# Pair rows ordered field by field, and the second group's products moved to VectorE

## The edit

The rows of a chunk are ordered by field first and then by shift (`f * 4 + r`), where they were ordered by shift first (`r * 32 + f`). The patterns of the transfers follow, so that the outermost count is 32 or 128 where it was 3 or 4; the filter's rows are put in this order on the host and loaded in two transfers, with no memory to zero first. The far chunk takes 128 rows where it took 96, its low part in the upper 64. `xe` and the first copies have the new order too. The products of group 1, the far one among them, are made by VectorE ahead of its first period, and the chunks, the far parts and the relu of group 1 have other slots. Not shown: the same edits in the copies of ScalarE, the counts of the waits, and the far filter's split into two columns of chunks.

```diff
-            places, far, relu = [4, 6, 8, 13, 14], (9, 11), (15, 15, 17)
+            places, far, relu = [4, 6, 8, 10, 11], (6, 8), (13, 13, 14)
...
-        xe = sb("xe", [P, DIM, FIELDS])
+        xe = sb("xe", [P, PER_TILE, FIELDS, STEPS])
...
         def first_rows(shift, repeat):
...
-            return bass.AP(rows.tensor, rows.offset, [rows.ap[0], [1, STEPS], [repeat * DIM, SHIFTS], [DIM, FIELDS]])
+            return bass.AP(rows.tensor, rows.offset, [rows.ap[0], [1, STEPS], [DIM, FIELDS], [repeat * DIM, SHIFTS]])
...
-                    rows = x_rows[par, turn * FIELDS:(turn + 1) * FIELDS, :].rearrange("f (c b) -> c f b", b=P)
+                    rows = x_rows[par, turn * FIELDS:(turn + 1) * FIELDS, :].rearrange("f (c b) -> (f c) b", b=P)
                     sp.dma_start(rows, xt[:, par, :]).then_inc(x_rows_out, 16)
                 sp.wait_ge(x_rows_out, g * 2 * 16)
                 rows, fields = x_rows[par, :, :], [COLS, FIELDS]
-                sp.dma_start(x_here[:, par, :], bass.AP(rows.tensor, rows.offset, [[0, SHIFTS], fields, [1, COLS]]))\
+                sp.dma_start(x_here[:, par, :], bass.AP(rows.tensor, rows.offset, [fields, [0, SHIFTS], [1, COLS]]))\
                     .then_inc(x_here_in[par], 16)
                 for k in range(CHUNKS):
                     shift = ORDER[k] * SHIFTS
-                    outer = [0, 3] if ORDER[k] == FULL else [COLS, SHIFTS]
-                    there = bass.AP(rows.tensor, rows.offset + shift * COLS, [outer, fields, [1, COLS]])
+                    turns = [0 if ORDER[k] == FULL else COLS, SHIFTS]
+                    there = bass.AP(rows.tensor, rows.offset + shift * COLS, [fields, turns, [1, COLS]])
                     sp.dma_start(chunk(par, k), there).then_inc(x_there_in[par][k], 16)
...
-            sp.wait_ge(w0_zeroed, 1)
-            sp.dma_start(w0_sb[:, 0, 0:FULL, :],
-                         w0_a[0:ZCOLS, :].rearrange("(c p) n -> p c n", p=P)).then_inc(w0_in, 16)
...
+            for part, w0 in enumerate((w0_a, w0_b)):
+                sp.dma_start(w0_sb[:, part, :, :], w0.rearrange("(c p) n -> p c n", p=P)).then_inc(w0_in, 16)
...
-                pool.tensor_tensor(z_far[0:FAR_ROWS, par, :], x_here[0:FAR_ROWS, par, :], z_far[0:FAR_ROWS, par, :],
-                                   ALU.mult).then_inc(z_far_ready, 1)
+                pool.tensor_tensor(z_far[:, par, :], x_here[:, par, :], z_far[:, par, :], ALU.mult)\
+                    .then_inc(z_far_ready, 1)
...
-            for steps in (slice(STEPS, 2 * STEPS), slice(2 * STEPS, DIM)):
-                pool.tensor_copy(xe[:, steps, :], emb[:, 0, :, steps].rearrange("p f d -> p d f")).then_inc(xe_ready, 1)
+            for groups in (slice(1, 2), slice(2, PER_TILE)):
+                rows = emb[:, 0, :, :].rearrange("p f (g c) -> p g f c", c=STEPS)[:, groups, :, :]
+                pool.tensor_copy(xe[:, groups, :, :], rows).then_inc(xe_ready, 1)
...
-                    if g == 0 and c == 0:
-                        for i in range(FULL):
-                            if i == SPLIT.index(CHUNKS - 1):
-                                far_product(1)
-                            product(1, i)
...
-                rows = slice(2 * FIELDS, 3 * FIELDS)
+                rows = slice(HALF_ROWS, P)
                 dve.tensor_tensor(z_far_3[rows, :], z_far[rows, g % 2, :], z_far_3[rows, :].bitcast(F32), ALU.subtract)\
...
             add_sum1(0)
+            dve.wait_ge(x_here_in[1], landed(1))
+            for k in range(CHUNKS):
+                dve.wait_ge(x_there_in[1][k], landed(1))
+                dve.tensor_tensor(chunk(1, k), x_here[:, 1, :], chunk(1, k), ALU.mult)\
+                    .then_inc(first_z_far if ORDER[k] == FULL else first_z, 1)
...
-                pe.transpose(xt_ps[:, 0:P], xe[:, d:d + STEPS, :].rearrange("p d f -> p (d f)"), ident[:, :])\
+                pe.transpose(xt_ps[:, 0:P], xe[:, gt, :, :].rearrange("p f c -> p (f c)"), ident[:, :])\
```

More of the change, by code:

```diff
@@ L23 @@
 COLS = STEPS * P
-OFFSETS = FIELDS // 2 + 1
-PAIRS = FIELDS * (FIELDS // 2) + FIELDS // 2
 FULL = FIELDS * (FIELDS // 2) // P
@@ L29 @@
 SHIFTS = P // FIELDS
-FAR_ROWS = 3 * FIELDS
+HALF_ROWS = P // 2
 SPLIT = [k for k in range(CHUNKS) if ORDER[k] != FULL]
-ZCOLS = FULL * P
 BANKS = FIELDS * N2 // 512
@@ L123, in dlrm_tower @@
         w0_sb = z[:, 1, :, :].rearrange("p a (b n) -> p (a b) n", n=N1)\
-            .rearrange("p (w c) n -> p w c n", w=2)[:, :, 0:FULL + 1, :]
-        w0_sum = sb("w0_sum", [P, FULL + 1, N1])
+            .rearrange("p (w c) n -> p w c n", w=2)[:, :, 0:FULL + 2, :]
+        w0_sum = sb("w0_sum", [P, FULL + 2, N1])
         w0_far_3 = sb("w0_far_3", [P, N1], F32R)
+        w0_far_part = sb("w0_far_part", [P, 2, N1], F32R)
         w1_hi = sb("w1_hi", [P, FIELDS * N2], F32R)
@@ L186, in dlrm_tower @@
         gathered = sem("gathered")
-        w0_zeroed = sem("w0_zeroed")
         w0_summed = sem("w0_summed")
@@ L208, in dlrm_tower @@
         w0_far_hi_ready = sem("w0_far_hi_ready")
+        w0_far_low = sem("w0_far_low")
         w0_far_ready = sem("w0_far_ready")
@@ L251, in chunk @@
         def chunk(par, k):
-            return z_far[0:FAR_ROWS, par, :] if ORDER[k] == FULL else z[:, par, ORDER[k], :]
+            return z_far[:, par, :] if ORDER[k] == FULL else z[:, par, ORDER[k], :]
         def scalar_of(step, slot, j):
@@ L268, in first_rows @@
             rows = emb[:, 0, shift, 0:STEPS]
-            return bass.AP(rows.tensor, rows.offset, [rows.ap[0], [1, STEPS], [repeat * DIM, SHIFTS], [DIM, FIELDS]])
+            return bass.AP(rows.tensor, rows.offset, [rows.ap[0], [1, STEPS], [DIM, FIELDS], [repeat * DIM, SHIFTS]])
         def first_columns(kind):
-            return first_x[:, kind, :, :].rearrange("p c (r f) -> p c r f", f=FIELDS)
+            return first_x[:, kind, :, :].rearrange("p c (f r) -> p c f r", f=FIELDS)
         def run_of(step):
@@ L406, in copy_xe @@
                 act.wait_ge(xt_made, tile * PER_TILE - 1)
-                for steps in (slice(0, STEPS), slice(STEPS, DIM)):
-                    act.activation(xe[:, steps, :], emb[:, tile % 2, :, steps].rearrange("p f d -> p d f"), ACT.Copy)\
-                        .then_inc(xe_ready, 1)
+                for groups in (slice(0, 1), slice(1, PER_TILE)):
+                    rows = emb[:, tile % 2, :, :].rearrange("p f (g c) -> p g f c", c=STEPS)[:, groups, :, :]
+                    act.activation(xe[:, groups, :, :], rows, ACT.Copy).then_inc(xe_ready, 1)
             def copy_xt(g):
@@ L418, in far_high @@
             def far_high(g):
-                if g:
-                    act.wait_ge(z_far_ready, g)
+                if g > 1:
+                    act.wait_ge(z_far_ready, g - 1)
                 else:
-                    act.wait_ge(first_z_far, 1)
+                    act.wait_ge(first_z_far, g + 1)
                 if g:
                     act.wait_ge(chunk_done, (g - 1) * CHUNKS + ORDER.index(FULL) + 1)
-                act.activation(z_far_3[0:FAR_ROWS, :], z_far[0:FAR_ROWS, g % 2, :], ACT.Copy).then_inc(z_far_hi_ready, 1)
+                act.activation(z_far_3[:, :], z_far[:, g % 2, :], ACT.Copy).then_inc(z_far_hi_ready, 1)
             def relu_high(g):
@@ L479, in _ @@
             act.wait_ge(w0_summed, 1)
-            act.activation(w0_far_3[0:FAR_ROWS, :], w0_sum[0:FAR_ROWS, FULL, :], ACT.Copy).then_inc(w0_far_hi_ready, 1)
+            act.activation(w0_far_part[:, :, :], w0_sum[:, FULL:FULL + 2, :], ACT.Copy).then_inc(w0_far_hi_ready, 1)
             act.wait_ge(w1_in, 16)
@@ L638, in period @@
                         add_scaled(block, slot)
-            dve.memset(w0_sb[:, :, :, :], 0.0).then_inc(w0_zeroed, 1)
             dve.memset(wd_sb, 0.0).then_inc(mlp_zeroed, 1)
             dve.memset(dense_3[:, :, :, :], 0.0).then_inc(dense_3_zeroed, 1)
-            dve.wait_ge(w0_in, (3 + 2 * 3) * 16)
+            dve.wait_ge(w0_in, 2 * 16)
             dve.tensor_tensor(w0_sum[:, :, :], w0_sb[:, 0, :, :], w0_sb[:, 1, :, :], ALU.add).then_inc(w0_summed, 1)
             dve.wait_ge(w0_far_hi_ready, 1)
-            low_rows = slice(FIELDS, 2 * FIELDS)
-            dve.tensor_tensor(w0_far_3[low_rows, :], w0_sum[low_rows, FULL, :], w0_far_3[low_rows, :].bitcast(F32),
-                              ALU.subtract).then_inc(w0_far_ready, 1)
+            dve.tensor_tensor(w0_sum[:, FULL + 1, :], w0_sum[:, FULL + 1, :], w0_far_part[:, 1, :].bitcast(F32),
+                              ALU.subtract).then_inc(w0_far_low, 1)
+            dve.wait_ge(w0_far_low, 1)
+            dve.tensor_tensor(w0_far_3[:, :], w0_far_part[:, 0, :].bitcast(F32), w0_sum[:, FULL + 1, :], ALU.add)\
+                .then_inc(w0_far_ready, 1)
             dve.wait_ge(dense_3_zeroed, 1)
@@ L679, in _ @@
                 dve.wait_ge(first_t, 1 + 1 + ORDER[k])
-                rows, kind = slice(0, FAR_ROWS if ORDER[k] == FULL else P), 1 + ORDER[k]
```

(34 more changed lines are left out.)

## What the kernel has to compute

```python
e = jnp.stack([tbl_0[ids[:, 0]], ..., tbl_31[ids[:, 31]]], axis=1)      # 1024 x 32 x 32
x0 = prev = e
for W in (filter_0, filter_1):                                            # (1, 32*32, 128), (1, 32*128, 128)
    z = jnp.einsum('bhd,bmd->bhmd', x0, prev).reshape(b, h * m, d)
    cur = jax.nn.relu(jnp.einsum('bpd,pn->bnd', z, W[0]))
    prev = cur; outs.append(cur)
z = jnp.sum(jnp.concatenate(outs, axis=1), axis=-1)                       # 1024 x 256
h = jnp.maximum(jnp.concatenate([z, dense_ctx], axis=1) @ W_top1 + b_top1, 0.0)
h = jnp.maximum(h @ W_top2 + b_top2, 0.0)
y = h @ W_top3
```

## Baseline

| | us |
|---|---|
| median of 3 runs (1771.2 to 1772.6) | 1772.38 |
| the profiled execution | 1772.17 |
| its span | 1770.4 |
| TensorE matmul busy (96%) | 1703.8 |
| VectorE busy (87%) | 1547.5 |
| ScalarE busy (84%) | 1481.2 |
| GpSimd busy (77%) | 1365.0 |

### Its profile

How to read it: one execution, slowest core, us unless ns; L and a number is a source line. 1 busy time by engine, 2 the same in 40 slices (tenths; PEclk the granted TensorE clock), 3 DMA queues, 4 the chain that set the end, 5 groups by cost and what they waited for, 6 DMA issues and landing times.

```text
span 1770.4 us, 27152 instructions
## 1 busy us (share of the span) xinstructions
PE 1703.8 (96%) x6935; PEld 1286.5 (73%) x6935; DVE 1547.5 (87%) x4024; ACT 1481.2 (84%) x5364; POOL 1365.0 (77%) x1091
## 2 busy tenths in 40 slices
PE   0799999999999999999999999999999999999998
PEld 0577777777777777777777777777777777777776
DVE  2488898998999899998989989899898889989895
ACT  2588888888888888888988898888888888888885
POOL 7499967988688976889679886898768998666650
PEclk9999999999999999999999999999999999999999
DMA  4222211221121221122112211212212221211100
GB/s 102 75 72 63 65 72 60 64 76 60 60 75 61 63 72 67 59 71 73 57 66 76 61 62 72 67 59 73 69 60 66 75 58 64 73 59 59 71 1 1
DMA packets 78480, 113.18 MB, mean 64 GB/s; under 512 B 8802, under 2 KB 30626, under 8 KB 78323
## 3 DMA queue, kind: packets, MB, share of 16 engines
q1 hardware_dynamic: 70131, 107.23, 17.0%
q0 software_dynamic: 8192, 4.21, 2.3%
HBM read 103.16 MB, written 8.26 MB: 63 GB/s over the span
## 4 chain that ended last, share of the span: by engine, by line
PE 72%; DVE 11%; ACT 6%; issue 6%; POOL 5%; DMA 0%; DVEq 0%; POOLq 0%; ACTq 0%
PE g_ps L737 20%; PE g_ps L738 20%; PE g_ps L739 20%; PE c_ps L722 10%; DVE run L567 7%; DVE run L575 4%; ACT scaled L437 3%; ACT g_ps L446 2%; POOL emb L330 2%; POOL z L351 1%; POOL scaled L344 1%; PE c_ps L715 1%; POOL z_far L356 0%; ACT xe L408 0%; POOL scaled L338 0%
## 5 line engine op out<-in xcount | busy, mean ns | idle before, releaser
L737 PE MATMUL g_ps<-w_hi,p_hi 128*128 128x512 f32 x2048 | 915.3, 447 | 12.9 <-DVE run L575 8.4
L437 ACT ACTIVATE scaled<-g_ps,emb 128x128 f32<-128x128 f32 x3072 | 886.6, 416 | 47.5 <-PE g_ps L739 44.4
L739 PE MATMUL g_ps<-w_hi,p_lo 128*128 128x512 f32 x2048 | 802.6, 392 | 0.0
L738 PE MATMUL g_ps<-w_lo,p_hi 128*128 128x512 f32 x2048 | 801.9, 392 | 0.0
L446 ACT ACTIVATE g_ps<-g_ps,emb 128x128 f32<-128x128 f32 x2048 | 590.4, 386 | 166.4 <-PE g_ps L739 166.1
L567 DVE SCALAR_TENSOR_TENSOR run<-g_ps,emb,run 128x128 f32<-128x128 f32 x2048 | 575.9, 343 | 56.0 <-PE g_ps L739 19.3
L737 PEld LDWEIGHTS g_ps<-w_hi,p_hi 128*128 128x128 f32 x2048 | 385.0, 188 | 179.4 <-issue 57.5
L344 POOL TENSOR_TENSOR scaled<-scaled 128x512 f32<-128x512 f32 x256 | 342.3, 1337 | 203.2 <-ACT scaled L437 185.1
L738 PEld LDWEIGHTS g_ps<-w_lo,p_hi 128*128 128x128 f32 x2048 | 385.5, 188 | 129.3 <-issue 60.8
L739 PEld LDWEIGHTS g_ps<-w_hi,p_lo 128*128 128x128 f32 x2048 | 384.5, 188 | 84.2
L575 DVE TENSOR_TENSOR run<-g_ps,run 128x512 f32<-128x512 f32 x512 | 352.4, 688 | 102.5 <-ACT g_ps L446 80.5
(11 more groups left out here) (107 smaller groups left out, 435.7 us busy)
## 6 DMA issues: line engine op xcount, KB each, us to landing
z<-x_rows SPq DMA_DIRECT2D x252, 256.0 KB
x_here<-x_rows SPq DMA_DIRECT2D x63, 256.0 KB
z_far<-x_rows SPq DMA_DIRECT2D x63, 192.0 KB
x_rows<-xt SPq DMA_DIRECT2D x126, 64.0 KB
emb<-tbl,ids_sb POOLq DMA_INDIRECT x256
z<-W_top SPq DMA_DIRECT2D x2, 512.0 KB, 5.5
z<-w_a SPq DMA_DIRECT2D x1, 256.0 KB, 2.5
z<-w_b SPq DMA_DIRECT2D x1, 192.0 KB, 2.6
```

The costliest lines, as they stand in the source:

```text
L437: last = act.activation(scaled[:, step % SCALED_BUFS, (at * HPB + j) * N2:(at * HPB + j + 1) * N2], ring(step, slot)[:, j * N2:(j + 1) * N ...
L737: pe.matmul(to, hi, w_hi, start=True, stop=False)
L738: pe.matmul(to, hi, w_lo, start=False, stop=False)
L739: pe.matmul(to, lo, w_hi, start=False, stop=True).then_inc(ready, 1)
```

## A guess before measuring

Past the start TensorE was taken to bound the kernel; gains lay between 50 and 92 us: 3.5 (wait) + 2 (slow clock) + 1 (slots) - 0.5 (new waits), about 6 us, giving 1766.3 us, range 1762.0 to 1770.0.

## Timing with the edit

Change in run time: -0.79%.

The changed kernel takes 1758.39 us (median of 4 runs, 1758.1 to 1759.2) against 1772.49 us of the kernel before in the same runs: a ratio of 0.9921, with a 95% interval of 0.9904 to 0.9938, or about 14 us less. The prediction of 1766.3 us (1762.0 to 1770.0) had the direction right and less than half of the size.

The account below looks back on a forecast made before the run.

Parts of the forecast that it names:

- the hole at the start: Between 50 and 92 us, group 1's first chunk matmul waits 3.5 us for GpSimd's product; VectorE's products remove that.
- the transfers as the condition: The gain needs group 1's rows landed; between 60 and 70 us transfers moved only 95 GB/s.
- The way to the other side: Transfers stay near 95 GB/s, VectorE's first accumulation starts about 4 us later: about 1776.5 us; slower by over 0.2%, chance 0.07.
- the expected rate: With 32 rows outside, transfers reach 281 GB/s or better, the rate of the loads between 10 and 20 us.
- the slow clock behind it: Matmuls after group 1's first-product wait run at reduced clock, average 0.86; removing that wait saves about 2 us.
- the slots: Earlier far and relu slots in group 1 take about 1 us out of the waits for z_far and p_lo.
- new waits: At the start, ring buffers come free late, costing about 0.5 us against the gain.
- nothing to be had past the start: From 200 to 1000 us TensorE is busy 794.89 of 800 us; faster transfers or lighter GpSimd buy nothing there.

## Afterwards

### Why the prediction was right in direction and wrong in size

**The main cause.** By the relus of successive groups, 7.5 of the 14 us came at the start, up to the relu of group 2, from VectorE's products and the new slots; the prediction had 6 us there and was nearly right. Another 6.1 us came behind it, where the prediction had nothing, and these hang on ScalarE's shorter copy into `xe`, the layout of the embeddings that TensorE transposes. With this copy alone made long again in the finished kernel, the whole kernel took 1772.1 us, and the part from the relu of group 2 to that of group 63 took 1601.4 us, where it takes 1588.6 with the short copy and took 1594.7 in the kernel before: without the short copy 6.7 us would have been lost there.

The parts need each other. The new order of rows with its transfers alone, the copy and the products left as they were, made the kernel slower: 1778.2 us, 0.34% above the kernel before. With the short `xe` copy added it took 1766.9 us (0.33% below), which puts 0.67%, about 12 us, on the copy, the largest part; the seven intervals with a copy, each 1.74 us shorter, account for all of it. With VectorE's products for group 1 it took 1761.2 us, and with the new slots 1758.4 us.

**Right: the hole at the start, and who fills it.** The prediction said that TensorE's 3.5 us wait for the first product of group 1 goes when VectorE makes the products in its idle time. With the products put back on GpSimd the wait was there again, 3.5 us long, and the relu of group 2 came 49.5 us after that of group 0 instead of 42.0. In the changed kernel the five products run from 56.7 to 59.8 us, ahead of TensorE's first use of them, as the prediction had it. The granted clock between 60 and 70 us is 1.00 instead of 0.86, without the hole ahead of it.

**Right: the transfers as the condition.** The way to the other side, with rows that land late and a VectorE that waits for them, was tried by keeping the old transfers. The kernel then took 1773.6 us against 1773.4, VectorE waited 9.1 us for rows and TensorE 3.9 us for VectorE. So slow transfers cost the whole gain at the start, but not the 4 us on top of it that the prediction's 1776.5 us had, although the rows landed later than it said: VectorE's first accumulation began 8.3 us later than in the kernel before, not 4. The transfers did reach the expected rate: about 300 GB/s instead of about 100. The Trainium skill's page "DMA: Bandwidth & Descriptors", in the section on why a DMA increments its semaphore by 16, says that the number of engines that share a transfer is the largest number up to 16 that divides the slowest dimension of both patterns. The traces agree: with 4 outside the engines' time is used to 0.26, with 32 outside to 0.8 and 0.9 in the bursts.

**Mis-sized: the start, 6 us predicted, 7.5 measured.** The prediction took 5.5 us for the hole and the slow clock behind it, 1 us for the slots, and 0.5 us off for new waits. With the slots alone put back, groups 0 to 2 took 44.2 us instead of 42.0, so the slots bring 2.1 us, mostly the second wait for p_lo (the low part of the relu's result), which is gone whole (1.6 us). The other 5.35 us came with VectorE's products, for 5.5 us predicted. No new wait on the ring shows in its place.

**Wrong: nothing to be had past the start.** This is the step that put the time out of the range: with the 7.5 us of the start alone the kernel would have taken about 1765 us. The prediction read 794.89 us of matmul in 800 us as a TensorE that is bound by itself, held that faster transfers or a lighter GpSimd buy nothing there, and so priced no edit for the steady part. It measured 6.1 us. The matmuls' busy time counts as busy what is partly waiting: from the relu of group 6 to that of group 7, at a clock of 1.00, the same 108 matmuls were busy for 25.77 us in the changed kernel and for 26.28 us in the one with the long copy. Over the whole kernel the same 6,935 matmuls fell from 1703.8 to 1695.7 us, a part of which is the slow clock of the start. The distance between the starts of the relu in successive groups showed the loss: 25.78 us in most groups, but 26.2 us once per tile, where ScalarE copies `xe`. The change's new layout of `xe`, which the prediction did not look at, cut these two copies from 2.42 to 1.34 us.

**Why 1.1 us on an engine that has slack is worth up to 1.8 us to TensorE.** In the finished kernel with the long copy, the banks that ScalarE scales come late, VectorE waits 0.9 us, and its next three operations on SBUF each begin while GpSimd adds. They took 1.75, 1.52 and 1.71 us, each ending about 0.55 us after GpSimd's operation; in the changed kernel, begun in a gap of GpSimd or at the very end of its operation, the last two took 0.69 and 0.68 us. TensorE then waited 1.2 us for VectorE, and the interval was 27.5 us instead of 25.76; the other 0.5 us stand in the profile as longer matmuls. The Trainium skill's page "SBUF — State Buffer", in its section on the two separate sides, says that VectorE and GpSimd share one pair of ports, that an operation of VectorE with two inputs in SBUF can be held off by GpSimd, and that the pair is locked for a whole instruction. The durations agree. That this chain makes the difference is read from the traces at the copies; no run took away the overlap alone.

**Against the kernel before directly, the copy's share looks smaller.** There the long copy cost only 0.46 us a tile, since one of the three operations (0.68 us) fell into a gap of GpSimd. The new transfers turned this into 1.8 us, and the short copy took it all out. The net gain past group 2 is 6.1 us: 3.2 us at the copies, 0.8 us in groups 3 to 6, 2.5 us at groups 18 to 20, 1.8 us lost at groups 45 and 46, and about 1.4 us in small steps elsewhere. The two single items are places where the order of VectorE and GpSimd falls badly once (VectorE's additions `run<-run` take up to 2.5 us there); they moved with edits that do not touch those groups. The loss at groups 45 and 46 shows in all four kernels in which VectorE makes group 1's products and in none of the four others, and it takes back the 1.9 us by which groups 3 to 6 are shorter with these products than with GpSimd's. Why an edit of the start moves it is open. Why the new transfers raise the price of the long copy is left open: GpSimd is earlier against the relu there (its last addition before it waits for ScalarE at the copy begins 5.0 us behind the relu instead of 7.4), but transfers and the wider far chunk were not parted. The far chunk's product took GpSimd 1.29 us with 128 rows and 1.30 with 96, so its duration is not the reason.

### What to carry to other kernels

Before calling an engine bound by its busy share, measure the distance between one recurring instruction in successive rounds; a round that is longer than its neighbours points to a loss of which the busy share says nothing. Price every edit of a layout at both ends: the transfer it was made for, and each copy that reads or writes the new layout. And try the parts of a change alone as well as together: here the transfers alone made the kernel slower, VectorE's products alone did nothing, and the two with a shorter copy gave 0.8%.

### What the runs showed of the hardware

- ScalarE's copies of 1,024 elements per partition into `xe`: 2.42 us with reads 32 elements apart and neighbouring writes, 2.3 us with four neighbouring reads and writes 32 apart, 2.43 us with reads 32 apart and writes 4 apart, 1.34 us with four neighbouring reads and neighbouring writes. Of these forms only the one with neighbours at both ends is short. The Trainium skill's page "SBUF — State Buffer", in its section on the DMA port swizzle, says that SBUF has lines of 16 bytes, four elements of this type, and that each access that crosses to another line pays. The reads agree with that, and the 2.3 us show that the writes have to be neighbours as well.
- VectorE's additions with both inputs in SBUF take 0.68 us for 512 columns alone. When they begin during an operation of GpSimd they end 0.54 to 0.66 us after it (104 cases in the changed kernel); when they begin about 0.3 us ahead of one they are held off too and take 2.1 us.
